# Attention steps of a fused RWKV and local-attention kernel: q turned ahead of k's projection on TensorE, and its product with the sines ahead of the first division on VectorE

## The chip, the cores and the metric

One Trainium2 chip, all 8 cores. Each core works on one of 8 sequences of 2048 tokens with 1024 channels; nothing is exchanged between cores. The metric is the device time of the slowest core in microseconds, the median of three runs. The engines of a core are called PE (TensorE), ACT (ScalarE), DVE (VectorE), POOL (GpSimd) and SP (SyncE) in the profile; PEld is TensorE's loading of weights.

## The reference

```python
xn = layernorm(x)
s = rwkv(xn, ...)                      # recurrent layer
x = x + s * silu(ffn(xn, ...))         # ffn: DEPTH = 2 layers of _layer

def _layer(x, wqkv, qs, ksc, wo, lg, lb, w1, b1, w2, b2):
    h = shift_token(x)
    q, k, v = jnp.split(h @ wqkv, 3, axis=-1)      # 8 heads of 64
    q = l2norm(q) * qs
    k = l2norm(k) * ksc
    q, k = rotary_xpos(q, k)
    o = local_attention(q, k, v)                   # windows of 512, each with the one before
    x = x + o @ wo
    ...

def rotary_xpos(q, k):
    ...
    q = q * cos * scale + rotate_half(q) * sin * scale
    k = k * cos / scale + rotate_half(k) * sin / scale
    return q, k
```

## The kernel before, in words

The program of each engine is written out by hand, in order; engines wait for each other by semaphores. The stages follow one another: layernorm and turning (p0), projections of the recurrent layer (p1), its scan in chunks (p2), and then for each of two layers `l` attention, the first and the second product of the feed-forward part; at the end the output product (p6).

The attention of a layer takes 4 windows `w` of 512 tokens, each in 4 pairs of heads `ic`: 16 steps `i`. Step `i` finishes pair `ic` of window `w`: its two value products, one for each head (`pe_values`, line 1358, 8 matmuls, or 4 in window 0), and the scores of the step after it (`pe_scores`, lines 1339 and 1344, in 8 pairs, in window 0 4). In between stands the front for pair `ic` of window `w + 1`: the projections of q, k and v (`pe_front`, q and k in line 1295, v in line 1291, 8 matmuls each), and with `wo` the output product of the window before (`pe_out`, line 1369, twice 4 matmuls). Windows 0 to 2 have a front (12 steps a layer, 24 in all), windows 1 to 3 an output product.

The front of q goes through four engines. TensorE projects it; ScalarE copies it from PSUM (`act_copy_qk`, line 1443). VectorE squares it and multiplies it with the cosines (`dve_cos`, lines 1577 and 1580). TensorE turns the copy's halves by a matmul with a permutation (`pe_turn`, line 1311) into the bank `R_BANK`; VectorE multiplies that with the sines (`dve_sin`, line 1588), and so frees the bank. TensorE then adds up the squares into the same bank (`pe_square_sums`, line 1320 for q, 1323 for k); ScalarE makes the norm of that (`act_norm_q`, lines 1462 and 1464: logarithm, exponential). K's turn uses the bank next and waits for q's logarithm. VectorE adds q's two products (`dve_q_sum`, line 1597) and scales (`dve_q_end`). K goes the same way with line 1472 for its norm.

The denominators go beside this: after a value product ScalarE takes its logarithm (`act_den`, line 1499), then the exponential of the negative (line 1502), and VectorE multiplies (`dve_div`, line 1629: the division). Both heads' value products use one bank, `O_BANK`, so the second waits for the first division. On ScalarE k's copy stands between the first denominator's logarithm and its exponential; the exponentials of the scores (line 1487) are spread over the step, and q's norm stands behind the fourth pair of them.

What sets the order around the change is the text of `pe_attn` and `dve_attn` alone. Their waits in the places of the change:

```python
# pe_turn, q
e.wait_ge(s("a_qb"), g + 1)        # q's copy by ScalarE
e.wait_ge(s("a_rk"), 2 * g - 1)    # the logarithm of k's norm of the step before
# pe_square_sums, q
e.wait_ge(s("a_sq"), 2 * g + 1)    # q squared
e.wait_ge(s("a_t2"), 2 * g + 1)    # the product with the sines
# dve_sin, q
e.wait_ge(s("a_turn"), 2 * g + 1)  # the turn by TensorE
# dve_div
e.wait_ge(s("a_rcp"), 2 * (2 * g + hh) + 2)   # the denominator's exponential
```

Of the kernel before, what the change touches and what calls it, by code (L numbers as in the profile page):

```python
# [1184 lines left out]
def order(w):  # L1185

    return (3, 4, 2, 5, 1, 6, 0, 7) if w else (4, 5, 6, 7)
# [36 lines left out]
def wait_f_free(e, m, s, l, what, w, part):  # L1224

    n = F_NO[what, w, part]
    if n >= 2 or l:
        lp, (wh, pw, pp) = (l, F_USES[n - 2]) if n >= 2 else (l - 1, F_USES[n - 2])
        per = 8 if wh == "o" else 4
        e.wait_ge(s(F_FREED[wh]), per * (4 * lp + pw) + pp + 1)  # L1230
    else:
        e.wait_ge(s("p2_msk"), 4 * NC)
        e.wait_ge(s("p2_S"), 2 * NC - 1)
    return m.pb[F_BANK + n % 2]
# [46 lines left out]
def pe_front(e, m, s, l, what, w, part):  # L1281
    t = e.e
    e.wait_ge(s("a_wq"), 16 * (l + 1))
    if l:
        e.wait_ge(s("g_xf"), 64)
        e.wait_ge(s("a_xb"), 28 + w + 1)
    bank = wait_f_free(e, m, s, l, what, w, part)
    for k in range(8):
        sh = 1 if k >= 4 else 0
        if what == "v":  # L1290
            i = t.matmul(bank, m.xn_at(k, w * 512 + part * 128, 128, sh), m.lay[l].wq[:, k * 1536 + 1024:(k + 1) * 1536],  # L1291
                         start=(k == 0), stop=(k == 7))
        else:
            o = k * 1536 + (512 if what == "k" else 0) + part * 128
            i = t.matmul(bank, m.lay[l].wq[:, o:o + 128], m.xn_at(k, w * 512, 512, sh), start=(k == 0), stop=(k == 7))  # L1295
    i.then_inc(s("a_" + what + "m"), 1)


def pe_turn(e, m, s, l, what, w, ic):

    g = 16 * l + 4 * w + ic
    if what == "q":
        e.wait_ge(s("a_qb"), g + 1)
        e.wait_ge(s("a_rk"), 2 * g - 1)
        x = m.lay[l].qb
        e.wait_ge(s("p2_ysb"), NC)
    else:
        e.wait_ge(s("a_kb"), g + 1)
        e.wait_ge(s("a_rq"), 2 * g + 1)
        x = m.lay[l].kb  # L1310
    e.e.matmul(m.pb[R_BANK], m.perm, x, start=True, stop=True).then_inc(s("a_turn"), 1)


def pe_square_sums(e, m, s, l, what, w, ic):
    t = e.e
    g = 16 * l + 4 * w + ic
    e.wait_ge(s("a_sq"), 2 * g + (1 if what == "q" else 2))
    e.wait_ge(s("a_t2"), 2 * g + (1 if what == "q" else 2))
    if what == "q":
        i = t.matmul(m.pb[R_BANK], m.blk, m.lay[l].sq[0], start=True, stop=True)  # L1320
    else:
        for kt in range(4):
            i = t.matmul(m.pb[R_BANK][:, 2 * kt:2 * kt + 2], m.lay[l].sq[1][:, kt * 128:(kt + 1) * 128], m.blockones,
                         start=True, stop=True)
    i.then_inc(s("a_ss"), 1)
# [48 lines left out]
def pe_attn(e, m, s, l):  # L1374
    e.wait_ge(s("consts_b"), CONSTS_B)
    for ic in range(5):
        if ic < 4:
            pe_front(e, m, s, l, "q", 0, ic)
        if ic > 0:
            pe_square_sums(e, m, s, l, "q", 0, ic - 1)  # L1380
            pe_turn(e, m, s, l, "k", 0, ic - 1)
        if ic < 4:
            pe_front(e, m, s, l, "k", 0, ic)
        if ic > 0:
            pe_square_sums(e, m, s, l, "k", 0, ic - 1)
        if ic < 4:
            pe_front(e, m, s, l, "v", 0, ic)
            pe_turn(e, m, s, l, "q", 0, ic)
        if l == 0 and ic < 3:
            pe_turn2(e, m, s, NC - 3 + ic)  # L1390
    e.wait_ge(s("p2_yt"), NC)
    for j in range(4):
        pe_scores(e, m, s, l, 0, 0, j)
    for i in range(16):
        w, ic = divmod(i, 4)
        wn, icn = divmod(i + 1, 4)
        left = [(wn, icn, j) for j in range(len(order(wn)))] if i < 15 else []
        front, wo = w + 1 < NW, w > 0

        def scores(n):  # L1400
            for _ in range(n):
                if left:
                    pe_scores(e, m, s, l, *left.pop(0))

        scores(2)
        if front:
            pe_front(e, m, s, l, "q", w + 1, ic)
        scores(1)
        pe_values(e, m, s, l, w, ic, 0)
        if front:  # L1410
            pe_front(e, m, s, l, "k", w + 1, ic)
            pe_turn(e, m, s, l, "q", w + 1, ic)
        scores(1)
        if i in (13, 14):
            pe_ln_e2(e, m, s, l, i - 13)
        if wo:
            pe_out(e, m, s, l, w - 1, 2 * ic)
        if front:
            pe_square_sums(e, m, s, l, "q", w + 1, ic)
        scores(1)  # L1420
        pe_values(e, m, s, l, w, ic, 1)
        if front:
            pe_turn(e, m, s, l, "k", w + 1, ic)
        scores(1)
        if front:
            pe_front(e, m, s, l, "v", w + 1, ic)
        scores(1)
        if front:
            pe_square_sums(e, m, s, l, "k", w + 1, ic)
        if wo:  # L1430
            pe_out(e, m, s, l, w - 1, 2 * ic + 1)
        scores(1)
        if i in (12, 13):
            pe_ln_mean(e, m, s, l, i - 12)
# [134 lines left out]
def dve_cos(e, m, s, l, what, w, ic):  # L1569

    v = e.e
    g = 16 * l + 4 * w + ic
    j = 0 if what == "q" else 1
    x = (m.lay[l].qb, m.lay[l].kb)[j]
    e.wait_ge(s("a_" + what + "b"), g + 1)
    e.wait_ge(s("a_ss"), 2 * (g - 1) + j + 1)
    v.tensor_tensor(m.lay[l].sq[j], x, x, ALU.mult).then_inc(s("a_sq"), 1)
    e.wait_ge(s("a_tab"), 4 * (4 * l + w + 1))
    e.wait_ge(s("a_qf" if j == 0 else "a_kf"), g)
    v.tensor_tensor(m.lay[l].t1[j], x, m.lay[l].rope[w % 2][:, 1024 * j:1024 * j + 512], ALU.mult).then_inc(s("a_t1"), 1)  # L1580


def dve_sin(e, m, s, l, what, w, ic):
    g = 16 * l + 4 * w + ic
    j = 0 if what == "q" else 1
    e.wait_ge(s("a_turn"), 2 * g + j + 1)
    e.wait_ge(s("a_kf" if j == 0 else "a_t3"), g + j)
    e.e.tensor_tensor(m.lay[l].t2, m.pb[R_BANK], m.lay[l].rope[w % 2][:, 1024 * j + 512:1024 * j + 1024],  # L1588
                      ALU.mult).then_inc(s("a_t2"), 1)
# [34 lines left out]
def dve_div(e, m, s, l, w, ic, hh):  # L1624
    g = 16 * l + 4 * w + ic
    num = 64 * hh
    e.wait_ge(s("a_rcp"), 2 * (2 * g + hh) + 2)
    e.wait_ge(s("a_om"), 8 * (4 * l + w - 1))
    e.e.tensor_tensor(m.lay[l].of[w % 2][num:num + 64, ic * 512:(ic + 1) * 512], m.pb[O_BANK][num:num + 64, :],  # L1629
                      m.lay[l].rden[num:num + 64, :], ALU.mult).then_inc(s("a_div"), 1)  # L1630
# [9 lines left out]
def dve_attn(e, m, s, l):  # L1640
    dve_rope(e, m, s, l, 0)
    if l == 0:
        dve_norm2(e, m, s, NC - 1)
        dve_gated2(e, m, s, NC - 2)
    for ic in range(4):
        dve_cos(e, m, s, l, "q", 0, ic)
        dve_cos(e, m, s, l, "k", 0, ic)
        dve_sin(e, m, s, l, "q", 0, ic)
        dve_q_sum(e, m, s, l, 0, ic)
        dve_sin(e, m, s, l, "k", 0, ic)  # L1650
        dve_k_end(e, m, s, l, 0, ic)
        dve_q_end(e, m, s, l, 0, ic)
        dve_k_scale(e, m, s, l, 0, ic)
        if l == 0 and ic == 0:
            dve_gated2(e, m, s, NC - 1)
    if l == 0:
        dve_attn_late(e, m, s)
    for i in range(16):
        w, ic = divmod(i, 4)
        front, wo = w + 1 < NW, w > 0  # L1660
        if front and ic == 0:
            dve_rope(e, m, s, l, w + 1)
        if front:
            dve_cos(e, m, s, l, "q", w + 1, ic)
        dve_div(e, m, s, l, w, ic, 0)
        if front:
            dve_cos(e, m, s, l, "k", w + 1, ic)
            dve_sin(e, m, s, l, "q", w + 1, ic)
        if wo:
            dve_residual(e, m, s, l, w - 1, 2 * ic)  # L1670
        if front:
            dve_q_sum(e, m, s, l, w + 1, ic)
        dve_div(e, m, s, l, w, ic, 1)
        if i >= 14:
            dve_ln_apply(e, m, s, l, i - 14, 0, 4)
        if front:
            dve_sin(e, m, s, l, "k", w + 1, ic)
            dve_q_end(e, m, s, l, w + 1, ic)
            dve_k_end(e, m, s, l, w + 1, ic)
            dve_k_scale(e, m, s, l, w + 1, ic)  # L1680
        if wo:
            dve_residual(e, m, s, l, w - 1, 2 * ic + 1)
        if i in (13, 14):
            dve_ln_var(e, m, s, l, i - 13)
        if i >= 14:
            dve_ln_apply(e, m, s, l, i - 14, 4, 8)
# [628 lines left out]
```

## Time and profile before

| | |
|---|---|
| median of 3 runs | 2346.22 us (2345.56 to 2346.92) |
| profiled execution, its time | 2346.39 us |
| its span, core 2 (slowest; the others 2331.1 to 2344.4) | 2344.8 us |
| busy: TensorE | 1931.1 us (82%) |
| busy: VectorE | 1115.1 us (48%) |
| busy: ScalarE | 849.9 us (36%) |
| busy: GpSimd | 382.3 us (16%) |
| mean granted TensorE clock, core 2 | 0.919 |

The span runs from the first to the last instruction of the core; the execution's time is 1.6 us longer. Busy shares are means over all stages. The granted clock is the share of TensorE's full clock, 2.4 GHz, that it was given; its lower level is 1.2 GHz. A row of the order of time gives the start, the duration, the engine, the line, what was written and read, how many instructions the row joins, and in brackets how long the engine had been idle before it and what ended that.

### The profile page before, as it was taken

The page shows a single profiled execution, that of the slowest core. Times are in us where ns is not written, and L with a number is a line of the kernel's source. Part 1 is how long each engine was busy: PE and PEld are TensorE (multiplying, and loading weights), DVE is VectorE, ACT ScalarE, POOL GpSimd, SP SyncE. Part 2 cuts the span into 40 slices and gives each one's busy share as a digit, 9 for nine tenths or more (in the row PEclk, how much of TensorE's full clock was granted, in tenths as well). Part 3 has the DMA queues.
Part 4 walks back from the last instruction along what each step waited for, and adds up shares of the span by engine and source line. Part 5 has one row for each costly group of instructions (what it writes and reads, how often), then busy time and mean ns, then how long its engine had stood idle before and what let it go on. Part 6 is the DMA issues. An engine that isn't in the chain of part 4 may idle for free.

```text
span 2344.8 us, 31315 instructions; the slowest of 8 cores (2331.1 to 2344.8 us)
## 1 busy us (share of the span) xinstructions
PE 1931.1 (82%) x10067; PEld 877.1 (37%) x10240; DVE 1115.1 (48%) x1621; ACT 849.9 (36%) x1546; POOL 382.3 (16%) x398
## 2 busy tenths in 40 slices
PE   2699888725577878679999999778877799999998
PEld 1233333324433333234444444333332344444444
DVE  5688888549964342552222223443335422222455
ACT  5234233224456777321111002567763111110122
POOL 1010101137720004530000000000055200001000
PEclk9799999955588999889999999889998899999999
DMA  9611111485410001003222242100010122225344
GB/s 212 107 41 54 41 46 50 122 134 126 109 42 10 1 1 28 10 7 57 36 42 41 38 76 42 26 10 1 1 28 9 29 44 36 37 37 81 81 155 160
DMA packets 93309, 129.41 MB, mean 55 GB/s; under 512 B 41856, under 2 KB 59392, under 8 KB 93152
## 3 DMA queue, kind: packets, MB, share of 16 engines
q0 software_dynamic: 28928, 71.05, 18.0%
q1 hardware_dynamic: 64224, 56.35, 8.1%
q8 instruction: 88, 1.44, 0.3%
q14 instruction: 69, 0.57, 0.1%
HBM read 156.48 MB, written 29.36 MB: 79 GB/s over the span
## 4 chain that ended last, share of the span: by engine, by line
PE 68%; DVE 10%; issue 9%; ACT 6%; DMA 3%; POOL 2%; SPq 1%; DVEq 0%; ACTq 0%; POOLq 0%
PE ps L1858 24%; PE pw L1988 10%; PE pw L1295 5%; PE pw L784 4%; PE ps L2046 3%; PE pw L1358 3%; PE pw L808 3%; PE ps L1339 3%; PE pw L2070 2%; DMA arena<-v_d 2%; PE ps L1344 2%; PE ps L756 2%; POOL arena L1833 2%; PE pw L1369 1%; DVE arena L1588 1%
## 5 line engine op out<-in xcount | busy, mean ns | idle before, releaser
L1858 PE MATMUL ps<-arena 128*128 128x512 bf16 x2760 | 616.3, 382 | 36.5 <-DVE arena L1876 33.1
L1858 PEld LDWEIGHTS ps<-arena 128*128 128x128 bf16 x2816 | 275.1, 98 | 377.1 <-issue 47.9
L1876 DVE SCALAR_TENSOR_TENSOR arena<-ps,arena 128x512 bf16<-128x512 f32 x176 | 131.4, 749 | 464.6 <-ACT arena L1869 464.6
L1869 ACT ACTIVATE arena<-ps,arena 128x512 bf16<-128x512 f32 x176 | 120.9, 687 | 521.7 <-PE ps L1858 521.6
L1988 PE MATMUL pw<-arena 128*128 128x512 bf16 x1035 | 227.1, 379 | 1.1
L1487 ACT ACTIVATE arena<-ps,arena 128x512 bf16<-128x512 f32 (+1 forms) x448 | 204.3, 524 | 28.1 <-PE ps L1344 26.1
L1629 DVE TENSOR_TENSOR arena<-pw,arena 64x512 bf16<-64x512 f32 x64 | 44.1, 688 | 235.5 <-ACT arena L1502 235.5
L1988 PEld LDWEIGHTS pw<-arena 128*128 128x128 bf16 x1056 | 103.3, 98 | 124.6
L1845 POOL DMA_DIRECT2D arena<-w1p x44 | 23.5, 536 | 707.1 <-PE ps L1858 416.4
L808 PE MATMUL pw<-arena 128*128 128x512 bf16 x500 | 121.9, 389 | 10.0 <-ACT arena L720 6.7
L543 DVE SCALAR_TENSOR_TENSOR arena<-ps,arena 128x512 bf16<-128x512 f32 x160 | 115.8, 739 | 20.8 <-PE ps L756 20.5
L1295 PE MATMUL pw<-arena 128*128 128x512 bf16 x494 | 121.9, 390 | 2.5 <-DVE arena L2004 1.2
L784 PE MATMUL pw<-arena 128*128 128x512 bf16 x496 | 122.0, 387 | 2.0 <-issue 1.6
L1358 PE MATMUL pw<-arena 128*128 128x384 bf16 (+3 forms) x442 | 83.6, 335 | 27.8 <-DVE arena L1629 25.0
L1833 POOL TENSOR_SCALAR arena<-arena 128x512 bf16<-128x512 f32 x64 | 80.9, 1272 | 113.5 <-DVE arena L1824 113.5
L2001 DVE TENSOR_TENSOR arena<-arena,pw 128x512 f32<-128x512 f32 x64 | 44.0, 688 | 106.1 <-PE pw L1988 102.7
L756 PE MATMUL ps<-arena 32*128 32x512 bf16 x160 | 61.8, 407 | 36.0 <-DVE arena L543 31.8
L1339 PE MATMUL ps<-arena 64*128 64x512 bf16 (+1 forms) x448 | 82.2, 320 | 5.5 <-ACT arena L1487 3.3
L2083 ACT ACTIVATE arena<-arena 128x512 f32<-128x512 f32 x32 | 20.2, 630 | 165.5 <-DVE arena L2100 165.5
L2046 PE MATMUL ps<-arena 128*128 128x512 bf16 x344 | 77.3, 379 | 0.4
L1291 PE MATMUL pw<-arena 128*128 128x512 bf16 x253 | 72.5, 437 | 4.7 <-ACT arena L1443 4.7
L808 PEld LDWEIGHTS pw<-arena 128*128 128x128 bf16 x512 | 46.9, 99 | 73.0 <-issue 26.1
(181 smaller groups left out, 2649.6 us busy)
## 6 DMA issues: line engine op xcount, KB each, us to landing
arena<-w1p POOLq DMA_DIRECT2D x44, 512.0 KB, 6.2
arena<-w2p POOLq DMA_DIRECT2D x32, 352.0 KB, 6.0
arena<-x POOLq DMA_DIRECT2D x16, 512.0 KB, 4.3
out<-arena SPq DMA_DIRECT2D x16, 512.0 KB, 2.8
arena<-x SPq DMA_DIRECT2D x3, 2048.0 KB, 23.0
arena<-wqkv POOLq DMA_DIRECT2D x2, 3072.0 KB, 25.6
kk_d<-arena SPq DMA_DIRECT2D x32, 128.0 KB, 1.9
rq_d<-arena SPq DMA_DIRECT2D x32, 128.0 KB, 1.9
```

The source lines that it names most:

```text
L784: i = t.matmul(m.pb[4 + bank_at(u, 2 * ct + j)], m.W["w_" + nm][:, k * C + ct * 128:k * C + ct * 128 + 128], m.oper[OPER[nm]][:, k * TS:(k ...
L808: i = t.matmul(m.pb[4 + bank_at(u, 16 + j)], m.oper[nm][:, k * TS + ts_ * 128:k * TS + ts_ * 128 + 128], m.W["w_" + nm][:, k * C + nh * 51 ...
L1295: i = t.matmul(bank, m.lay[l].wq[:, o:o + 128], m.xn_at(k, w * 512, 512, sh), start=(k == 0), stop=(k == 7))
L1339: t.matmul(m.pb[S_BANK + 2 * (j % 2) + hh][:, 0:n], kf[r0:r0 + 64, ic * 512 + (kt % 4) * 128:ic * 512 + (kt % 4 + 1) * 128], m.lay[l].aq[r ...
L1358: i = t.matmul(m.pb[O_BANK][:, tq0:tq0 + n], m.lay[l].vt[(w if kt >= 4 else w - 1) % 3][:, c:c + 128], m.lay[l].at[g % 2][hh][:, o:o + n], ...
L1487: e.e.activation(m.lay[l].at[g % 2][hh][:, o:o + n], m.pb[S_BANK + 2 * (j % 2) + hh][:, 0:n], AF.Exp, scale=m.lay[l].rk8[:, c:c + 1]).then ...
L1833: e.e.tensor_scalar(m.xn_at(ct, t * 512, 512), y.scr[i % 3], y.lngv[:, ct:ct + 1], y.lnbv[:, ct:ct + 1], ALU.mult, ALU.add).then_inc(s("g_ ...
L1858: i = e.e.matmul(m.pb[2 * (n % 2) + a], y.w1[p % 4][:, k * 256 + a * 128:k * 256 + a * 128 + 128], m.xn_at(k, t * 512, 512), start=(k == 0 ...
L1869: e.e.activation(y.ggb[n % 2], m.pb[2 * (n % 2) + 1], AF.Gelu, bias=y.b1v[:, 2 * p + 1:2 * p + 2]).then_inc(s("g_gg"), 1)
L1876: e.e.scalar_tensor_tensor(y.h4[p][:, t * 512:(t + 1) * 512], m.pb[2 * (n % 2)], y.b1v[:, 2 * p:2 * p + 1], y.ggb[n % 2], ALU.add, ALU.mul ...
L1988: i = t.matmul(m.pb[4 + n % 4], m.lay[l].w2[r][:, k * 128:(k + 1) * 128], m.lay[l].h4[11 * half + k][:, tt4 * 512:(tt4 + 1) * 512], start= ...
L2046: i = t.matmul(m.ps[2 + co % 2], m.w2h[:, co * 1408 + k * 128:co * 1408 + (k + 1) * 128], m.lay[1].h4[11 + k][:, tt4 * 512:(tt4 + 1) * 512 ...
```

## The change

In the steps of the attention loop with a front, `pe_attn` issues q's turn ahead of k's projection, no longer behind it, and `dve_attn` issues q's product with the sines ahead of the first division, no longer behind k's square and cosine product. The prologue of each layer (the front of window 0) stays as it is.

```diff
@@ -1408,8 +1408,8 @@
         scores(1)
         pe_values(e, m, s, l, w, ic, 0)
         if front:
+            pe_turn(e, m, s, l, "q", w + 1, ic)
             pe_front(e, m, s, l, "k", w + 1, ic)
-            pe_turn(e, m, s, l, "q", w + 1, ic)
         scores(1)
         if i in (13, 14):
             pe_ln_e2(e, m, s, l, i - 13)
@@ -1662,10 +1662,10 @@
             dve_rope(e, m, s, l, w + 1)
         if front:
             dve_cos(e, m, s, l, "q", w + 1, ic)
+            dve_sin(e, m, s, l, "q", w + 1, ic)
         dve_div(e, m, s, l, w, ic, 0)
         if front:
             dve_cos(e, m, s, l, "k", w + 1, ic)
-            dve_sin(e, m, s, l, "q", w + 1, ic)
         if wo:
             dve_residual(e, m, s, l, w - 1, 2 * ic)
         if front:
```

TensorE in a step of window 1, before, from the end of the first value product to the square sums:

```order
L1358 MATMUL pw<-arena 128x128 x2
L1295 MATMUL pw<-arena 128x512 x8
L1311 MATMUL pw<-arena 128x512
L1339 MATMUL ps<-arena 128x384 x2
L1344 MATMUL ps<-arena 128x128 x2
L1369 MATMUL pw<-arena 128x512 x4
L1320 MATMUL pw<-arena 128x512
```

and with the change:

```order
L1358 MATMUL pw<-arena 128x128 x2
L1311 MATMUL pw<-arena 128x512
L1295 MATMUL pw<-arena 128x512 x8
L1339 MATMUL ps<-arena 128x384 x2
L1344 MATMUL ps<-arena 128x128 x2
L1369 MATMUL pw<-arena 128x512 x4
L1320 MATMUL pw<-arena 128x512
```

The turn (line 1311) went past the eight matmuls of k's projection (line 1295); the square sums (line 1320) stay behind the pair of scores and the output product.

VectorE in the same step, before, with what each waits for:

```order
L1577 TENSOR_TENSOR arena<-arena 128x512 [waits a_qb,a_ss]
L1580 TENSOR_TENSOR arena<-arena 128x512 [waits a_tab,a_qf]
L1629 TENSOR_TENSOR arena<-pw,arena 64x512 [waits a_rcp]
L1577 TENSOR_TENSOR arena<-arena 128x512 [waits a_kb,a_ss]
L1580 TENSOR_TENSOR arena<-arena 128x512 [waits a_kf]
L1588 TENSOR_TENSOR arena<-pw,arena 128x512 [waits a_turn]
L1636 TENSOR_TENSOR arena<-arena,pw 128x512 [waits a_om]
```

and with the change:

```order
L1577 TENSOR_TENSOR arena<-arena 128x512
L1580 TENSOR_TENSOR arena<-arena 128x512
L1588 TENSOR_TENSOR arena<-pw,arena 128x512
L1629 TENSOR_TENSOR arena<-pw,arena 64x512
L1577 TENSOR_TENSOR arena<-arena 128x512
L1580 TENSOR_TENSOR arena<-arena 128x512
L1636 TENSOR_TENSOR arena<-arena,pw 128x512
```

Q's product with the sines (line 1588) went past the first division (line 1629) and past k's square and cosine product. The order of ScalarE, GpSimd and SyncE is the same as before.

## Rows read from the trace of the kernel before

**Rows 1.** The page, part 4: shares of the span on the chain that ended last.
```profile
PE 68%; DVE 10%; issue 9%; ACT 6%; DMA 3%; POOL 2%; SPq 1%; DVEq 0%; ACTq 0%; POOLq 0%
```

**Rows 2.** TensorE's waits, 694 to 899 us: total, times, longest; line 1320 alone, 1506 to 1712.
```profile
PE pw L1320 <- DVE arena L1588: 27.2, 12, 2.9
PE pw L1323 <- DVE arena L1588: 12.0, 10, 1.8
...
  DVE arena L1588: 27.2, 12
```

**Rows 3.** In order of time, a step of window 2 in layer 0.
```profile
862.15 2.96 ACT L1487 ACTIVATE arena<-ps,arena 128x128 bf16<-128x128 f32 x6 [0.70 <-PE ps L1344]
...
865.45 0.60 ACT L1443 ACTIVATE arena<-pw 128x512 bf16<-128x512 f32 x1 [0.34 <-PE pw L1295]
...
866.55 0.42 DVE L1580 TENSOR_TENSOR arena<-arena 128x512 bf16<-128x512 bf16 x1
866.65 1.89 PE L1295 MATMUL pw<-arena 128*128 128x512 bf16 x8
...
868.38 0.38 PE L1311 MATMUL pw<-arena 128*128 128x512 bf16 x1
868.69 0.34 PE L1339 MATMUL ps<-arena 64*128 64x384 bf16 x2
868.75 0.60 ACT L1443 ACTIVATE arena<-pw 128x512 bf16<-128x512 f32 x1 [1.02 <-PE pw L1295]
...
869.76 1.03 ACT L1487 ACTIVATE arena<-ps,arena 128x384 bf16<-128x384 f32 x2
869.96 0.68 DVE L1629 TENSOR_TENSOR arena<-pw,arena 64x512 bf16<-64x512 f32 x1 [2.98 <-ACT arena L1502]
...
871.24 0.68 DVE L1588 TENSOR_TENSOR arena<-pw,arena 128x512 bf16<-128x512 f32 x1
...
872.06 0.38 PE L1320 MATMUL pw<-arena 128*128 128x512 bf16 x1 [1.95 <-DVE arena L1588]
...
872.59 0.69 ACT L1462 ACTIVATE arena<-pw,arena 128x512 f32<-128x512 f32 x1 [1.80 <-PE pw L1320]
872.71 1.25 PE L1358 MATMUL pw<-arena 128*128 128x512 bf16 x8
...
874.75 0.59 ACT L1499 ACTIVATE arena<-pw 64x512 f32<-64x512 f32 x1
...
878.51 0.24 PE L1323 MATMUL pw<-arena 128*128 128x2 bf16 x4 [1.80 <-DVE arena L1588]
```

**Rows 4.** In order of time, a step of window 0 in layer 0.
```profile
723.82 0.61 ACT L1443 ACTIVATE arena<-pw 128x512 bf16<-128x512 f32 x1
...
724.42 1.89 PE L1295 MATMUL pw<-arena 128*128 128x512 bf16 x8
...
727.53 0.60 ACT L1487 ACTIVATE arena<-ps,arena 128x128 bf16<-128x128 f32 x2
727.73 0.68 DVE L1629 TENSOR_TENSOR arena<-pw,arena 64x512 bf16<-64x512 f32 x1 [2.37 <-ACT arena L1502]
...
730.04 0.70 PE L1358 MATMUL pw<-arena 128*128 128x512 bf16 x4
730.36 0.69 ACT L1462 ACTIVATE arena<-pw,arena 128x512 f32<-128x512 f32 x1 [2.22 <-PE pw L1320]
...
731.19 0.54 PE L1311 MATMUL pw<-arena 128*128 128x512 bf16 x1 [0.44 <-ACT arena L1462]
731.53 3.46 PE L1291 MATMUL pw<-arena 128*128 128x512 bf16 x8
```

**Rows 5.** Stretches between square sums of q: start and end, length, busy times, clock (eighth).
```profile
761.58:890.00 128.42, 104.69 (x599) 45.90 (x610) 48.62 (x103) 90.54 (x189) 0.00 (x0) 0.95 0.00 1
1574.05:1702.16 128.11, 104.70 (x599) 45.85 (x610) 48.50 (x103) 90.41 (x189) 0.00 (x0) 0.95 0.00 1
872.06:890.00 17.94, 14.12 (x87) 6.26 (x88) 6.78 (x15) 12.93 (x27) 0.00 (x0) 1.00 0.00 1
```

## Prediction

> **What bounds the kernel now.** I read the page first. TensorE carries 68% of the chain that ended last, VectorE 10%, ScalarE 6% [rows 1]. So work taken off VectorE or ScalarE is worth nothing by itself; an idle stretch of TensorE that goes is worth something, if no other wait takes its place. Next I read whom TensorE waits for inside the two attention loops, from the first of the twelve steps with projections to the last. Each loop has 27.2 us in 12 waits of q's square sums (line 1320) for the product with the sines (line 1588), and the first has 12.0 us in waits of k's square sums (line 1323) for the same line [rows 2]. Twelve waits in twelve steps: every step stands there. Third I read one step in order of time. In it q's square sums start at 872.06 after 1.95 us of idleness, 0.14 us after q's sines end (871.24 + 0.68) [rows 3]. Those sines stand late for two reasons, both matters of order. VectorE has them behind the first division, which waits for ScalarE until 869.96, and behind two products of k. And TensorE turns q only at 868.38, behind k's eight projection matmuls, though q's copy had ended at 865.45 + 0.60 = 866.05 [rows 3]. The change moves both.
>
> **The steps of windows 1 and 2 (16), and the fourth of window 0 (2).** No instruction is added or removed; each of the 24 steps issues the same ones. No DMA and no instruction of GpSimd, SyncE or ScalarE moves. I follow the step of rows 3 through.
>
> The turn. It can start where k's projection starts now, at 866.65, since the copy it needs ended 0.6 us before. It ends at 867.03. What it costs is its slot: from its start to the next matmul were 0.31 us (868.38 to the scores at 868.69). K's projection begins 0.31 us later, and what follows on TensorE begins where it did.
>
> The sines. A TensorE result reached the next engine 0.21 us after its end (k's projection 866.65 + 1.89 = 868.54, its copy at 868.75). So the sines can start at 867.24; the cosine product that begins at 866.55 is over by 866.97. They end at 867.92, over 2 us before the first division wants VectorE. Ahead of the division they cost nothing: VectorE idles there. If that cover were gone, the price would be their 0.68 us per step.
>
> The path. K's projection 0.31 us later moves k's copy on ScalarE, which waits for it now; behind the copy stand the exponential of the denominator and a pair of score exponentials (869.76), all 0.31 us later. The pair then ends at 869.76 + 0.31 + 1.03 = 871.10. On TensorE the square sums are no longer held: they start when it arrives, 872.06 - 1.95 = 870.11, and end by 870.49. The logarithm of q's norm (line 1462), now at 872.59 after a wait for them, is then ready before ScalarE is. It starts at 871.10: a gain of 1.49 us, with the 0.31 us already paid.
>
> What is late next. The second value product (872.71, that is 0.65 us behind the square sums) would be reached at 870.76, but waits for the first division, which reads the bank it writes. The division moves to 869.96 + 0.31 = 870.27 and ends at 870.95; with 0.14 us of handover the product starts at 871.09. TensorE waits there 0.33 us, a new wait; k's turn, a pair of scores and v's projection stand behind it. It still ends at 871.09 + 1.25 = 872.34, and the second denominator's logarithm needs it only at 874.75 - 1.49 = 873.26. So from the logarithm of q on, ScalarE is what everything waits for, and all of it moves up by 1.49 us: second denominator, second division, k's sines, k's square sums at 878.51. Their own wait of 1.80 us stays, because both sides of it move. The next step begins 1.49 us earlier. I cost the fourth step of window 0 the same, as it also has eight score pairs. 18 x 1.49 = 26.8 us.
>
> **The first three steps of window 0 (6 in two layers).** They have four score pairs, and the longer wait, 2.9 us [rows 2]. Here q's copy ends at 723.82 + 0.61 = 724.43, and k's projection began at 724.42 [rows 4]. The turn must wait, by the handover seen where k's turn followed q's logarithm (730.36 + 0.69 = 731.05, turn at 731.19): 0.14 us. It starts at 724.57 and k's projection at 724.88, 0.46 us late. The pair of exponentials at 727.53 moves to 727.99 and ends at 728.59, and q's logarithm follows there and not at 730.36: 1.77 us. The value product behind the division gains less: division at 727.73 + 0.46, end 728.87, product at 729.01 and not 730.04, 1.03 us. Which of the two counts? ScalarE's, I think: the matmuls after that product ran at half clock (v's projection 3.46 us, against 1.89 for k's, both eight matmuls of one size) and have slack to give. Bounds: 1.03 below, the whole wait of 2.9 above; I take 1.77. 6 x 1.77 = 10.6 us.
>
> **The clock.** From the first to the last square sum of q with residuals around it there are seven steps, 128.42 us in one layer and 128.11 in the other, at a mean granted clock of 0.95. A step at 1.00 takes 17.94 us [rows 5]. Seven of those are 125.58, so the half-clock stretches cost 2.84 + 2.53 = 5.4 us. The step at 1.00 holds idle pieces of 1.95 and 1.80 us; the new one would hold 0.33 and 1.80. It is nearer to the step at full clock than to the others, so I take the 5.4 us as given back; bounds 0 and 5.4.
>
> The Trainium skill, "TensorE: Matmul & The Clock Gate", Part 1, says that half rate is the default and that activity lifts it. By that rule the first steps of window 0 would come up as well and might gain up to their whole wait, 17.4 us and not 10.6, which gives 2296.8 us. The trace agrees in direction at one place: after the wait of 2.9 us the eight matmuls of v's projection took 3.46 us and not 1.89. Nothing above rests on it.
>
> **Sum.** 26.8 + 10.6 + 5.4 = 42.8 us. The profiled execution took 2346.39 us, 0.17 above the median of the three runs, so the forecast is 2346.39 - 42.8 = 2303.6 us. No step after the loops has a reason to change: what they wait for ends earlier by the same amount.
>
> **The rivals.**
> 1. *All of the idleness goes.* If TensorE alone set the steps and neither division nor logarithm held it, 2 x 27.2 + 5.4 = 59.8 us would go: 2286.6 us. For it speaks that TensorE is the engine of the chain; against it the division at 870.27, which the second value product cannot pass. Chance 0.06.
> 2. *The wait only moves.* If the second denominator and with it k's sines did not come earlier, k's square sums would wait 1.80 + 1.49 us and the step would keep its length: 2346 us. For it: k's square sums wait for line 1588 already, 12.0 us in the first loop. Against it: that wait hangs on ScalarE's chain, and its one wait in the middle (1.80 us before the logarithm) is the one that goes. Chance 0.03. The same time would come out if the change did nothing, which the order of both engines rules out.
> 3. *Slower: q's turn blocks TensorE.* The turn now stands ahead of k's projection and waits for ScalarE's copy of q. Once the copy is more than 0.6 us later, relative to TensorE, than in rows 3, k's projection, k's copy and the division are held for each further 1 us by 1 us, and from 0.6 + 1.49 = 2.1 us on the step is longer than before. If ScalarE fell behind by one run of the six exponentials that it works off ahead of the copy (2.96 us from 862.15 on), the turn would wait 2.96 - 0.6 = 2.36 us, and each of the 18 steps would lose 2.36 - 1.49 = 0.87 us: 15.7 us, less the gain of the other six lost as well, so 2362 us. For it: in rows 4 the copy is late already, by 0.14 us, and k's turn waiting 0.44 us held v's projection. Against it: ScalarE itself waited 0.34 us for q's projection before the copy, so it is ahead there, and it comes earlier by what TensorE does. Chance 0.04.
>
> On this third case the Trainium skill, same page, Part 2, step 1, says that matmuls keep program order and only weight loads are pulled ahead; the trace agrees, v's projection starting at 731.53 behind the turn at 731.19. By that rule nothing would run around a waiting turn, which is the price just given.
>
> **How the numbers follow.** The forecast has 0.87. Its own ends: without the clock and with 1.03 us in six steps, 26.8 + 6.2 = 33.0 us, 2313.4; with 2.9 us in six steps (the whole wait), 26.8 + 17.4 + 5.4 = 49.6 us, 2296.8. With a little for handovers that I took from single rows, the range is 2296 to 2315; it leaves out the three rivals and some of the forecast's own tails. About 0.2% (4.7 us) is what a measurement of this kernel can tell from no change. Faster by more than that are the forecast and the first rival, 0.93; within it the second, 0.03; slower the third, 0.04.
>
> **What would show it.** Right: q's square sums wait for nothing in the steps; the second value product waits some 0.3 us for the first division, more in window 0; q's turn starts before k's projection; the step with residuals takes about 16.4 us at a clock near 1.00; k's square sums still wait near 1.8 us. Wrong: a wait of q's turn for the copy over 0.5 us, the first division starting later than its exponential allows (q's sines in its way), k's square sums waiting over 3 us, or a granted clock that falls below 0.9 in the steps with residuals.

## The result

The changed kernel is faster by 1.2%: its time is 0.9882 of the kernel before (95% interval 0.9866 to 0.9897), 27.7 us of 2346.4, and 2318.5 us in the median of its 20 executions. In a second comparison on another occasion it was 0.9884 (0.9868 to 0.9900). The forecast was 2303.6 us, 42.8 us faster; the time lies above its range, which ended at 2315. Executions in which one die of the chip ran at a lower clock, whatever the kernel, are left out of the ratios.

The profiled execution of the changed kernel: 2316.77 us, slowest core 3. Its page, parts 1 and 4, beside [rows 1]:

```profile
span 2315.2 us, 31488 instructions; the slowest of 8 cores (2306.4 to 2315.2 us)
...
PE 1943.0 (84%) x10240; PEld 870.7 (38%) x10240; DVE 1117.5 (48%) x1621; ACT 849.2 (37%) x1546; POOL 381.8 (16%) x398
...
PE 69%; DVE 9%; issue 8%; ACT 7%; DMA 3%; POOL 2%; SPq 1%; DVEq 0%; ACTq 0%; POOLq 0%
```

VectorE's share of the chain is one point lower and ScalarE's one higher. Whom TensorE waits for in the first attention loop (687 to 884 us here; line, whom, total, times, longest):

```profile
PE pw L1323 <- DVE arena L1588: 20.3, 12, 2.2
PE pw L1358 <- DVE arena L1629: 8.0, 12, 1.7
```

The 27.2 us before q's square sums (line 1320) [rows 2] are gone altogether. In their place stands the new wait of the second value product (line 1358) for the first division, 8.0 us, and k's square sums wait longer than before, 20.3 us where they had 12.0: in window 0, where they had waited 0.8 us at most, they now wait 1.2 to 2.2 us. One step in order of time, to be laid beside [rows 3]:

```profile
762.03 0.60 ACT L1443 ACTIVATE arena<-pw 128x512 bf16<-128x512 f32 x1 [0.34 <-PE pw L1295]
...
763.23 0.38 PE L1311 MATMUL pw<-arena 128*128 128x512 bf16 x1
763.45 1.89 PE L1295 MATMUL pw<-arena 128*128 128x512 bf16 x8
...
763.78 0.69 DVE L1588 TENSOR_TENSOR arena<-pw,arena 128x512 bf16<-128x512 f32 x1 [0.23 <-PE pw L1311]
765.27 0.34 PE L1339 MATMUL ps<-arena 64*128 64x384 bf16 x2
...
765.55 0.60 ACT L1443 ACTIVATE arena<-pw 128x512 bf16<-128x512 f32 x1 [1.36 <-PE pw L1295]
...
766.53 0.38 PE L1320 MATMUL pw<-arena 128*128 128x512 bf16 x1
766.56 1.03 ACT L1487 ACTIVATE arena<-ps,arena 128x384 bf16<-128x384 f32 x2
766.76 0.68 DVE L1629 TENSOR_TENSOR arena<-pw,arena 64x512 bf16<-64x512 f32 x1 [2.28 <-ACT arena L1502]
...
767.48 0.68 ACT L1462 ACTIVATE arena<-pw,arena 128x512 f32<-128x512 f32 x1
767.59 1.25 PE L1358 MATMUL pw<-arena 128*128 128x512 bf16 x8 [0.24 <-DVE arena L1629]
...
773.40 0.24 PE L1323 MATMUL pw<-arena 128*128 128x2 bf16 x4 [1.81 <-DVE arena L1588]
```

The sines start at 763.78, right behind the turn, and end over 2 us before the division. The square sums start without a wait. Q's logarithm stands right behind the pair of exponentials (766.56) and waits for nobody. The value product waits 0.24 us and k's square sums 1.81 us. In this step all of that is what was forecast. What was not stands in the stretches between q's square sums (start and end, length, then busy times; the eighth number is the granted clock):

```profile
750.29:868.23 117.94, 103.49 (x611) 44.25 (x609) 49.28 (x102) 90.14 (x190) 0.00 (x0) 0.94 0.00 1
1549.68:1670.17 120.49, 106.05 (x610) 44.98 (x609) 49.32 (x102) 90.16 (x190) 0.00 (x0) 0.92 0.00 1
766.53:782.77 16.24, 14.17 (x89) 6.26 (x87) 6.87 (x14) 12.81 (x28) 0.00 (x0) 1.00 0.01 2
782.77:800.06 17.29, 15.23 (x88) 6.40 (x87) 6.92 (x14) 12.89 (x28) 0.00 (x0) 0.90 0.00 1
```

A step at full clock takes 16.24 us, 1.70 less than before [rows 5]. But most steps are not at full clock: they take about 17.3 us at 0.90. Seven steps at 16.24 would be 113.68, so the half-clock stretches cost 4.26 us in the first layer and 6.81 in the second, 11.1 together, where they had cost 5.4. They have become dearer and not much more frequent: on the two profiled cores ten of fourteen steps have one now and eight had one before, and over all eight cores it is 72 of 112 (seven steps, two layers, eight cores) and was 73. They also sit elsewhere. Before, such a stretch lay on the second value product, as in these rows of a step of the kernel before:

```profile
762.34 2.34 PE L1358 MATMUL pw<-arena 128*128 128x512 bf16 x8
...
768.85 0.24 PE L1323 MATMUL pw<-arena 128*128 128x2 bf16 x4 [1.09 <-DVE arena L1588]
```

The product takes 1.25 us at full clock. Part of its delay came back out of the wait behind it: k's square sums waited 1.09 us here, and 1.80 in the step at full clock of [rows 3]. In the changed kernel the half clock lies behind the wait of k's square sums, which stays 1.81 us in all fourteen steps, and reaches q's projection (1.89 us at full clock), first a step of window 0, then one with residuals:

```profile
725.37 3.46 PE L1295 MATMUL pw<-arena 128*128 128x512 bf16 x8
...
793.14 2.22 PE L1295 MATMUL pw<-arena 128*128 128x512 bf16 x8
```

Counted from the last k's square sums of the prologue to the last of the loop, the two loops took 211.30 + 210.98 us before and take 196.35 + 198.82 us now: 27.1 us less, close to the 27.7 us of the whole difference. The forecast had all of its 42.8 us in the loops, so 15.7 us are missing there, and not elsewhere.

### The profile page after: what moved, and what is told of

Its sections match the earlier page's. It is cut to its first block, busy times and chain, and to the rows that moved or that the text cites. A ratio compares the mean times of both kernels' runs of the same rounds, so it can differ in the third digit from the quotient of the medians.

```text
span 2315.2 us, 31488 instructions; the slowest of 8 cores (2306.4 to 2315.2 us)
## 1 busy us (share of the span) xinstructions
PE 1943.0 (84%) x10240; PEld 870.7 (38%) x10240; DVE 1117.5 (48%) x1621; ACT 849.2 (37%) x1546; POOL 381.8 (16%) x398
## 3 DMA queue, kind: packets, MB, share of 16 engines
q0 software_dynamic: 28928, 71.05, 17.3%
## 4 chain that ended last, share of the span: by engine, by line
PE 69%; DVE 9%; issue 8%; ACT 7%; DMA 3%; POOL 2%; SPq 1%; DVEq 0%; ACTq 0%; POOLq 0%
PE ps L1858 24%; PE pw L1988 10%; PE pw L1295 5%; PE pw L784 4%; PE ps L2046 3%; PE pw L808 3%; PE pw L1358 3%; PE ps L1339 2%; PE pw L2070 2%; DMA arena<-v_d 2%; PE ps L1344 2%; PE ps L756 2%; PE pw L1369 2%; POOL arena L1833 2%; ACT arena L1502 1%
## 5 line engine op out<-in xcount | busy, mean ns | idle before, releaser
L1988 PE MATMUL pw<-arena 128*128 128x512 bf16 x1056 | 228.2, 379 | 0.0
L1988 PEld LDWEIGHTS pw<-arena 128*128 128x128 bf16 x1056 | 103.1, 98 | 124.8
L1295 PE MATMUL pw<-arena 128*128 128x512 bf16 x512 | 138.6, 420 | 1.2 <-DVE arena L2004 1.2
L808 PE MATMUL pw<-arena 128*128 128x512 bf16 x512 | 124.1, 391 | 6.6 <-ACT arena L720 5.2
L784 PE MATMUL pw<-arena 128*128 128x512 bf16 x512 | 126.2, 391 | 0.0
L1358 PE MATMUL pw<-arena 128*128 128x512 bf16 x448 | 75.7, 312 | 42.9 <-DVE arena L1629 40.4
L1295 PEld LDWEIGHTS pw<-arena 128*128 128x128 bf16 x512 | 53.2, 106 | 62.8 <-issue 21.8
L1577 DVE TENSOR_TENSOR arena<-arena 128x512 bf16<-128x512 bf16 x64 | 26.7, 417 | 102.3 <-ACT arena L1443 102.3
```

What stands on the lines that cost most here:

```text
L784: i = t.matmul(m.pb[4 + bank_at(u, 2 * ct + j)], m.W["w_" + nm][:, k * C + ct * 128:k * C + ct * 128 + 128], m.oper[OPER[nm]][:, k * TS:(k ...
L808: i = t.matmul(m.pb[4 + bank_at(u, 16 + j)], m.oper[nm][:, k * TS + ts_ * 128:k * TS + ts_ * 128 + 128], m.W["w_" + nm][:, k * C + nh * 51 ...
L1358: i = t.matmul(m.pb[O_BANK][:, tq0:tq0 + n], m.lay[l].vt[(w if kt >= 4 else w - 1) % 3][:, c:c + 128], m.lay[l].at[g % 2][hh][:, o:o + n], ...
L1988: i = t.matmul(m.pb[4 + n % 4], m.lay[l].w2[r][:, k * 128:(k + 1) * 128], m.lay[l].h4[11 * half + k][:, tt4 * 512:(tt4 + 1) * 512], start= ...
```

## The experiments

The theory after the result (A): the order gives what was forecast or a little more; what is missing is half-clock time of TensorE, and it hangs on what TensorE does in the step. The rival (B): the clock does not hang on that, or the order itself gives less. All ratios are to the kernel before. In the rows of experiments 3, 4 and 8 line 1377 is the unused matmuls, and what stands behind them in the text is 7 lines further down: line 1595 there is the product with the sines (line 1588).

**1. The edit of TensorE alone.**

```diff
 # pe_attn as changed; dve_attn as before
         if front:
             dve_cos(e, m, s, l, "q", w + 1, ic)
-            dve_sin(e, m, s, l, "q", w + 1, ic)
         dve_div(e, m, s, l, w, ic, 0)
         if front:
             dve_cos(e, m, s, l, "k", w + 1, ic)
+            dve_sin(e, m, s, l, "q", w + 1, ic)
```

> Only the edit of TensorE's order: q's turn ahead of k's projection, the sines behind the first division and k's products as before. If the order of VectorE is what held the square sums, they wait as before, and k's projection begins one slot (0.21 us in the changed kernel's trace) later on the path of k's copy, first division and sines: 24 x 0.21 = 5.0 us slower than the kernel before, about 2351 us (2349 to 2354), square sums of q still waiting 1.9 to 3 us a step. If the place of the turn is what brought the gain, about 2318 us as with the whole change.

Measured: 1.0033 (1.0019 to 1.0046), 7.7 us slower, the upper end of what was expected. In order of time, the division, the sines and the square sums of one step:

```profile
855.10 0.68 DVE L1629 TENSOR_TENSOR arena<-pw,arena 64x512 bf16<-64x512 f32 x1 [3.20 <-ACT arena L1502]
...
856.38 0.67 DVE L1588 TENSOR_TENSOR arena<-pw,arena 128x512 bf16<-128x512 f32 x1
...
857.20 0.38 PE L1320 MATMUL pw<-arena 128*128 128x512 bf16 x1 [2.17 <-DVE arena L1588]
```

The wait is 2.17 us where it was 1.95: the slot on k's path is paid, 0.22 us a step, and nothing is gained (a step at full clock takes 18.17 us, and took 17.94). 24 x 0.22 = 5.3 us; the measured loss is 2.4 us more, and its interval (4.5 to 10.8 us) holds both.

**2. The edit of VectorE alone.**

```diff
 # dve_attn as changed; pe_attn as before
-            pe_turn(e, m, s, l, "q", w + 1, ic)
             pe_front(e, m, s, l, "k", w + 1, ic)
+            pe_turn(e, m, s, l, "q", w + 1, ic)
```

> Only the edit of VectorE's order: the sines ahead of the first division, q's turn behind k's projection as before. If the sines only have to be ahead of the division, they follow the turn (868.76 in the step shown of before, so 868.97 to 869.65) and are done when TensorE reaches the square sums at 870.11: the whole gain without the slot on k's path, 24 x 0.21 = 5 us below the changed kernel, about 2313 us; the first division must not start later than 869.96 in that step. If both parts are needed together, 2340 us or more.

Measured: 0.9871 (0.9847 to 0.9895), 30 us faster, within its interval the same as the whole change; the 5 us below it that were expected cannot be told.

```profile
785.34 0.38 PE L1311 MATMUL pw<-arena 128*128 128x512 bf16 x1
...
785.89 0.69 DVE L1588 TENSOR_TENSOR arena<-pw,arena 128x512 bf16<-128x512 f32 x1 [1.96 <-PE pw L1311]
...
786.90 0.38 PE L1320 MATMUL pw<-arena 128*128 128x512 bf16 x1
786.92 0.68 DVE L1629 TENSOR_TENSOR arena<-pw,arena 64x512 bf16<-64x512 f32 x1 [0.33 <-ACT arena L1502]
...
753.58:871.35 117.77, 104.80 (x610) 44.43 (x609) 49.39 (x102) 90.23 (x190) 0.00 (x0) 0.93 0.00 1
```

Here the sines wait for the late turn and are done before TensorE comes to the square sums and before the division may start. So VectorE's edit carries the gain of the steps with residuals; the turn did not have to move. The step at full clock is 16.02 us (753.58 to the next square sums at 769.60), 0.22 shorter than with both edits, but the half clock eats that up: in the first layer, at a mean clock of 0.93, seven steps take 117.77 us, as with both edits, and in the second 118.75 us where they took 120.49.

**3. Unused matmuls ahead of k's square sums.**

```diff
+def pe_fill(e, m, s, l, w, ic, after, n):
+    bank = wait_f_free(e, m, s, l, *F_USES[F_NO[after, w, ic] + 1])
+    for _ in range(n):
+        e.e.matmul(bank, m.perm, m.xn_at(0, w * 512, 512), start=True, stop=True)
...
         if front:
+            pe_fill(e, m, s, l, w + 1, ic, "v", 5)
             pe_square_sums(e, m, s, l, "k", w + 1, ic)
```

> The changed kernel with five matmuls of 512 columns, 24 times, ahead of k's square sums, into the bank that the next product overwrites; their results are used by nothing. Theory A, the missing gain is half-clock time that follows TensorE's idle piece of 1.8 us there: granted clock near 1.00 and 16.2 us in the steps with residuals, 11 us less in these in the profiled core, so 2305 to 2309 us. Theory B, the clock does not hang on that piece: 0.90 as in the changed kernel, 2318 us or a little more, as the added matmuls are only in the way.

Measured: 0.9790 (0.9771 to 0.9809), 49 us faster than the kernel before, with 120 matmuls more.

```profile
775.75 1.25 PE L1377 MATMUL pw<-arena 128*128 128x512 bf16 x5
777.73 0.24 PE L1323 MATMUL pw<-arena 128*128 128x2 bf16 x4 [0.74 <-DVE arena L1595]
...
754.62:868.21 113.59, 106.61 (x646) 46.52 (x644) 48.96 (x102) 89.92 (x190) 0.00 (x0) 1.00 0.00 1
1547.06:1660.64 113.58, 106.58 (x645) 46.51 (x644) 48.99 (x102) 89.80 (x190) 0.00 (x0) 1.00 0.00 1
...
711.26:723.88 12.62, 10.58 (x62) 4.67 (x61) 5.53 (x12) 9.24 (x20) 0.00 (x0) 1.00 0.00 1
736.60:754.62 18.02, 15.77 (x86) 6.52 (x85) 6.83 (x16) 13.58 (x29) 0.76 (x1) 0.91 0.21 30
```

No wait on the path moved: k's square sums still stand 0.84 us behind the start of k's sines. The clock is 1.00 in all fourteen steps with residuals, and each takes 16.23 us, as long as a step at full clock without the filling. A step of window 0 takes 12.6 or 12.7 us at 1.00, where the changed kernel took 12.5, 14.0 and 14.3 us in its first layer and the kernel before 14.5 to 14.8. Only the stretch from window 0 into window 1, the last row, keeps a half-clock piece in either layer. The two loops take 189.20 + 188.84 us, 44.2 less than before and 17.1 less than with the change alone. So the missing gain is half-clock time, as theory A has it; the gain is more than its 2305 to 2309 us, as window 0 gained too. Whether it is the idle piece that brings the clock down, this run does not show (see experiment 8).

**4. Unused matmuls in the kernel before.** Eight of them ahead of q's square sums, in the bank that v's projection takes next:

```diff
 # kernel before
         if front:
+            pe_fill(e, m, s, l, w + 1, ic, 8)
             pe_square_sums(e, m, s, l, "q", w + 1, ic)
```

> The kernel before with eight matmuls of 512 columns, 24 times, ahead of q's square sums, where TensorE idles 1.95 to 2.9 us; results used by nothing, no dependency moved. Theory A: clock near 1.00, steps with residuals at 17.9 us, 5.4 us less in these and up to 5 us less in the steps of window 0: 2336 to 2341 us. Theory B: 2346 us or slower, clock 0.91 as before.

Measured: 1.0044 (1.0028 to 1.0060), 10 us slower. Theory A missed. Theory B has the time right, but not the clock, which rose a little: 0.96 in the seven steps of the last row, 0.95 before.

```profile
871.78 1.90 PE L1377 MATMUL pw<-arena 128*128 128x512 bf16 x8
873.90 0.38 PE L1320 MATMUL pw<-arena 128*128 128x512 bf16 x1 [0.21 <-DVE arena L1595]
...
880.36 0.24 PE L1323 MATMUL pw<-arena 128*128 128x2 bf16 x4 [1.80 <-DVE arena L1595]
...
883.40 2.93 PE L1295 MATMUL pw<-arena 128*128 128x512 bf16 x8
...
763.61:893.14 129.53, 115.39 (x665) 50.35 (x666) 48.52 (x103) 90.96 (x189) 0.00 (x0) 0.96 0.00 1
```

With q's wait filled, the half clock moved to the place that it has in the changed kernel: behind the wait of k's square sums, on q's projection (2.93 us, not 1.89). There it costs more, 19.24 us from 873.90 to the next square sums at 893.14 where an undisturbed step takes 17.94. A step has two thin stretches, in which TensorE idles and has short matmuls around the idle piece: one at q's square sums, one at k's. Here filling the first was enough to shift the fall of the clock to the second. The change empties the first of its idleness too, and its falls sit at the second as well.

**5. VectorE's edit alone, with the filling of experiment 3.**

> Only the edit of VectorE's order, with the five unused matmuls ahead of k's square sums. If the clock alone kept this order from beating the whole change, the steps with residuals take 16.0 us at a clock of 1.00 throughout, 24 x 0.21 = 5 us below the changed kernel with the same filling (2297 us): 2292 us (2289 to 2295). If the place of the turn matters once the clock holds, 2297 us or more.

Measured: 0.9764 (0.9751 to 0.9778), 55 us faster, as expected:

```profile
748.98:860.98 112.00, 106.58 (x646) 46.50 (x644) 49.02 (x102) 89.81 (x190) 0.00 (x0) 1.00 0.00 1
```

16.00 us a step. With the clock held, leaving the turn where it was is worth the 0.22 us that its slot costs. The stretch from window 0 into window 1 is at 1.00 here, 15.47 us where experiment 3 has 18.02.

**6 and 7. Real work in the place of the filling.** The second output product ahead of k's square sums, in the changed kernel (6), and with VectorE's edit alone and the five unused matmuls in window 0 (7):

```diff
+        if wo:
+            pe_out(e, m, s, l, w - 1, 2 * ic + 1)
         if front:
             pe_square_sums(e, m, s, l, "k", w + 1, ic)
-        if wo:
-            pe_out(e, m, s, l, w - 1, 2 * ic + 1)
```

> The changed kernel with the second output product (line 1369, 0.87 us) ahead of k's square sums, so that real work takes up part of the 1.8 us there in windows 1 and 2; window 0 has no such product and stays. The pair of scores behind it comes 0.57 us earlier for ScalarE in the step at 773.40: 16 x 0.57 = 9 us. If the remaining 0.9 us still let the clock fall, 2309 us; if it holds in these steps, 11 us less again: 2298 us.

> VectorE's edit only, the second output product ahead of k's square sums in windows 1 and 2, and the five unused matmuls there in window 0. If the parts add up, 2292 us less 9 us: 2283 us (2280 to 2288). If the clock falls in the steps of windows 1 and 2, 2290 us or more.

Measured: (6) 0.9873 (0.9857 to 0.9888), the same as the change alone and slower than either expectation; (7) 0.9800 (0.9782 to 0.9819), worse than experiment 5, as expected for a falling clock. In (6):

```profile
773.02 0.24 PE L1323 MATMUL pw<-arena 128*128 128x2 bf16 x4 [0.95 <-DVE arena L1588]
...
775.06 3.28 PE L1295 MATMUL pw<-arena 128*128 128x512 bf16 x8
...
749.03:869.02 119.99, 110.48 (x599) 47.37 (x609) 49.01 (x102) 89.18 (x190) 0.00 (x0) 0.90 0.00 1
```

The wait shrank to 0.95 us and the pair of scores came earlier. Yet now the clock fell in every step of this core, on all of q's projection: 3.28 - 1.89 = 1.4 us, on a step of 17.14 us. Without that it would have been the 15.7 us that were expected. An idle piece half as long did not hold the clock.

In (7) the slowest core is at 0.90 in all fourteen steps, seven of them in 118.68 us. But on core 2 of the same execution the clock fell in only one of the first layer's seven steps:

```profile
743.31:852.02 108.71, 100.78 (x599) 45.38 (x609) 49.01 (x102) 89.09 (x190) 0.00 (x0) 0.98 0.00 1
```

So the order of the instructions alone does not decide whether the clock falls.

**8. The filling directly behind k's square sums,** so that the 1.8 us of idleness stay and the work comes after them:

```diff
             pe_square_sums(e, m, s, l, "k", w + 1, ic)
+            pe_fill(e, m, s, l, w + 1, ic, "v", 5)
```

> The changed kernel with the five unused matmuls directly behind k's square sums, not ahead of them: TensorE still idles 1.8 us there, but does as much work in the step as with the filling ahead. If the idle piece itself lets the clock fall, 0.90 and longer steps: 2318 us plus up to 24 x 1.07 = 26 us of matmuls in the way, 2325 to 2344 us. If the amount of work around that place holds the clock, 1.00 in the steps with residuals, with steps of 16.2 to 17.3 us: 2300 to 2320 us.

Measured: 0.9904 (0.9888 to 0.9919), 22.5 us faster than before.

```profile
775.13 0.24 PE L1323 MATMUL pw<-arena 128*128 128x2 bf16 x4 [1.81 <-DVE arena L1595]
775.26 1.24 PE L1377 MATMUL pw<-arena 128*128 128x512 bf16 x5
...
749.25:873.32 124.07, 108.42 (x633) 47.79 (x644) 49.40 (x102) 89.90 (x190) 0.00 (x0) 0.97 0.00 1
```

Five of the seven steps here take 17.33 us, the 16.24 of full clock and the 1.07 of the added matmuls; the other two are longer. The time fits neither theory (it is 2 us above the one end and below the other), the clock is nearer to the second. The idle piece is as long as in the changed kernel, and the clock falls in two steps of seven where it fell in four or six. That is the slowest core. Over all eight cores it fell in 7 of the 112 steps, where the change alone has 72, and on core 0 in none:

```profile
752.62:873.92 121.30, 106.78 (x646) 47.30 (x644) 49.44 (x102) 89.81 (x190) 0.00 (x0) 1.00 0.00 1
```

So the idle piece of 1.8 us does not bring the clock down by itself: with work behind it, it was there in 105 steps at 1.00.

**9. All together.** As 7, and four unused matmuls more behind the moved product in windows 1 and 2.

> VectorE's edit only, the second output product ahead of k's square sums, and unused matmuls behind it, four in windows 1 and 2, five in window 0. If only the half clock kept the moved product from gaining, the steps with residuals take about 15.5 us at 1.00: 16 x 0.55 = 9 us below the kernel with VectorE's edit and the filling (2290 us), 2281 us (2278 to 2285). If the clock falls all the same, 2295 us or more; if another wait takes the place, 2290 us.

Measured: 0.9709 (0.9695 to 0.9723), 68 us faster than the kernel before and 41 us faster than the change; 1 us better than the expected range.

```profile
747.35:854.54 107.19, 106.35 (x638) 47.32 (x637) 49.00 (x102) 89.20 (x190) 0.00 (x0) 1.00 0.00 1
```

15.31 us a step at 1.00. The moved product that gained nothing in 6 is worth 0.69 us a step once the clock holds. This version beats both kernels.

## Why the prediction was wrong

- **The turn.** It starts behind the first value product. In window 0, where 0.14 us of waiting was forecast, TensorE idles at most 0.08 us ahead of it in the profiled loop, and in the steps with residuals not at all. Its slot is 0.22 us (763.23 to 763.45), not 0.31: I had read the slot off a turn with a pair of scores behind it, and now a projection stands there. The third rival, the blocked turn, did not come; no run shows what it would cost here.
- **The sines, the square sums, the logarithm.** As forecast; the logarithm starts with ScalarE's own pace. The gain is 1.70 us a step at full clock and not 1.49: 0.09 us from the smaller slot, and 0.11 because the logarithm starts at 767.48 and not at the end of the exponentials (766.56 + 1.03 = 767.59).
- **What is late next.** The value product's wait was forecast at 0.33 us and is 0.24; k's square sums keep 1.81 us.
- **Window 0.** I took 1.77 us a step, and 1.49 for the fourth. With the clock held (experiment 3) a step takes 12.6 us and not 14.5 to 14.8, some 2 us less. In the changed kernel itself, counted between square sums of q, the first layer's steps gain 2.02 us at full clock (14.56 before, 12.54 now), then 0.85 and 0.26 us (14.83 and 14.54 us before, 13.98 and 14.28 now), as q's projection runs at half clock, and the stretch into window 1 is 0.76 us longer (17.21 before, 17.97 now).
- **The clock: the step that failed.** I argued that the new step holds less idleness than the step at 1.00 and is therefore nearer to full clock, took 5.4 us as given back and set the bounds at 0 and 5.4. The half clock costs 5.7 us more instead, in the steps with residuals alone, an error of 11.1 us. The larger gain at full clock makes up 2.9 us of that (14 x 0.21): the fourteen steps gain 18.1 us where 14 x 1.49 + 5.4 = 26.3 were forecast. The other 7.5 of the missing 15.7 us are in and around window 0, which gains 9.0 us in the two layers where 16.5 were forecast, and which I had costed without a change of its clock. The bound at 0 had no reason: a stretch at half clock can also move to a dearer place. Experiment 3 shows that half-clock time is the whole of the difference: with the clock at 1.00 nearly throughout and no wait on the path moved, the loops gain 44.2 us, against the 42.8 of the sum. My sign of being wrong here, a clock below 0.9 in the steps with residuals, was set too low: it is 0.90 in ten of fourteen.

The Trainium skill, "TensorE: Matmul & The Clock Gate", Part 1, ties the clock to TensorE's activity. Experiments 3, 5 and 9 agree: with work added the clock is 1.00 in all steps with residuals. My use of it was wrong: I compared the idleness of whole steps, while in experiment 4 the filling of one thin stretch left the fall of the clock to the other, and in experiment 8 the idleness stayed and the falls went.

What stays open: which quantity in a step decides. The length of the idle piece alone does not: a shorter one did not hold the clock (experiment 6, 0.95 us, half clock in 101 of the 112 steps of all cores), an unshortened one with work behind it mostly did (experiment 8, 1.81 us, 7 of 112). K's square sums, matmuls of 2 columns, and scores on 64 rows stand in that stretch too, and no run took them apart. Nor is it settled why the clock stayed at 1.00 in two steps of the first layer and fell in the next four, with the same order in all, or why cores differ in experiment 7.

## What to carry to other kernels

When a wait of TensorE is closed, cost what follows at both clock levels, and look where the next thin stretch lies: half-clock time need not vanish with a wait, it can move to matmuls that stand on the path. Ask of each half of an edit whether it is needed: here the order of VectorE carried the gain, and moving the turn cost its slot. A few unused matmuls in a known idle stretch are a quick test of whether the clock is what a kernel lacks, and here also a gain.

## What had not been expected of the hardware

Adding 120 matmuls made the changed kernel some 20 us faster (0.9790 against 0.9882 of the kernel before). The same kind of filling at the other idle place of the kernel before made it 10 us slower. And moving real work into the idle stretch left the time where it was, with the clock at 0.90 in every step with residuals of the slowest core, until four more unused matmuls brought it to 1.00 and the step from 17.0 us (experiment 7: 118.68 us for seven) to 15.31.
